# Edge layer of a graph network: products stored by input then tile, and message steps regrouped

## The edit

`prod` is stored by input and then tile, so that the halving transfer reads and writes one row of 8 x 4 x 48 numbers in each partition in place of four rows of 8 x 48. VectorE writes it, and TensorE reads it, through the new order. GpSimd weights gates and scalars in one product into a wider `z`, the gates ahead of the scalars; the waits follow, and `wg` goes. The second message step, which stood after tiles 2 and 3 of the second layer, now stands directly after the first step, behind tiles 0 and 1.

```diff
-        prod = sb("prod", [P, 2, HT, 16, OA])
+        prod = sb("prod", [P, 2, 16, HT, OA])
...
-        wg = sb("wg", [P, T, 8])
...
-        z = sb("z5", [P, 2, T, F])
+        z = sb("z5", [P, 2, T, 8 + F])
...
-                pool.dma_start(prod[:, h, :, 0:8, :].rearrange("p t u o -> p t (u o)"),
-                               prod[:, h, :, 8:16, :].rearrange("p t u o -> p t (u o)"),
+                pool.dma_start(prod[:, h, 0:8].rearrange("p u t o -> p (u t o)"),
+                               prod[:, h, 8:16].rearrange("p u t o -> p (u t o)"),
                                accum_op=ALU.add).then_inc(halved_a[h], 16)
...
-                edge_weight = weight_s[:, bass.ds(i * T, T)].unsqueeze(2).to_broadcast([P, T, 8])
+                edge_weight = weight_s[:, bass.ds(i * T, T)].unsqueeze(2).to_broadcast([P, T, 16])
                 pool.wait_ge(sumb_read, 2 * (i + 1))
-                if past(lo, 3):
-
-                    pool.wait_ge(z_done, i)
+                if past(lo, 4):
+
+                    pool.wait_ge(z_done, i - 1)
+                    pool.wait_ge(win_mm5, 2 * (i - 1))
                 pool.nop(nofuse=True)
-                pool.tensor_tensor(wg[:], th[:, b % 2, :, 8:16], edge_weight, ALU.mult).then_inc(weighted, 1)
-                if past(lo, 4):
-
-                    pool.wait_ge(win_mm5, 2 * (i - 1))
-                    pool.nop(nofuse=True)
-                pool.tensor_tensor(z[:, b % 2, :, 0:8], th[:, b % 2, :, 0:8], edge_weight, ALU.mult).then_inc(weighted, 1)
+                pool.tensor_tensor(z[:, b % 2, :, 0:16], th[:, b % 2], edge_weight, ALU.mult).then_inc(weighted, 1)
...
-                        mm = pe.matmul(p_suma[:, h * HT * OA:(h + 1) * HT * OA], ident[:], prod[:, h, :, u, :],
+                        mm = pe.matmul(p_suma[:, h * HT * OA:(h + 1) * HT * OA], ident[:], prod[:, h, u],
...
-                        mm = pe.matmul(p_win[q:q + F, 0:P], z[:, (b - 3) % 2, t], hot[:, (b - 3) % 2, t],
+                        mm = pe.matmul(p_win[q:q + F, 0:P], z[:, (b - 3) % 2, t, 8:8 + F], hot[:, (b - 3) % 2, t],
...
-                o = prod[:, h, t % HT:t % HT + 2]
+                o = prod[:, h, :, t % HT:t % HT + 2].rearrange("p u t o -> p t u o")
...
-                    dve.wait_ge(weighted, 2 * (i + 1))
-                    dve.tensor_tensor(z[:, r, :, 8:F].rearrange("p t (o k) -> p t k o", k=3), msg[:],
-                                      wg[:].unsqueeze(2).to_broadcast([P, T, 3, 8]), ALU.mult).then_inc(z_done, 1)
-                return [[one], [two], [three]]
+                    dve.wait_ge(weighted, i + 1)
+                    dve.tensor_tensor(z[:, r, :, 16:8 + F].rearrange("p t (o k) -> p t k o", k=3), msg[:],
+                                      z[:, r, :, 0:8].unsqueeze(2).to_broadcast([P, T, 3, 8]), ALU.mult).then_inc(z_done, 1)
+                return [[one, two], [], [three]]
...
-    w2 += [side_by_side(f2, 8, 0, 128, 256), side_by_side(f2, 8, 64, 192), side_by_side(f2, 8, 320)]
+    w2 += [side_by_side(f2, 8, 128, 0, 256), side_by_side(f2, 8, 192, 64), side_by_side(f2, 8, 320)]
```

More of the change, by code:

```diff
@@ L1095, in windows @@
                     if h == 0:
-                        pe.wait_ge(weighted, 2 * (i - 2))
+                        pe.wait_ge(weighted, i - 2)
                         pe.wait_ge(z_done, i - 2)
@@ L1204, in body @@
                     if past(lo, 4):
-                        act.wait_ge(weighted, 2 * (i - 3))
+                        act.wait_ge(weighted, i - 3)
                         act.wait_ge(z_done, i - 3)
```

## What the kernel has to compute

```python
s1 = concat(xs[:, :8], xd[:, :8])                  # E x 16
v1 = concat(xs[:, 8:], xd[:, 8:])                  # E x 16 x 3
w = mlp(emb, fc1_w1, fc1_w2)                       # Wss, Wvv, Wsv, Wvs: E x 16 x 8 each
vdot1 = einsum('euk,ek->eu', v1, sh1) / SQRT3
s_t = a1 * (einsum('eu,euw->ew', s1, Wss) + einsum('eu,euw->ew', vdot1, Wvv))
v_t = a1 * (einsum('eu,euw->ew', s1, Wsv)[:, :, None] * sh1[:, None, :] + einsum('euk,euw->ewk', v1, Wvs))
w2 = mlp(emb, fc2_w1, fc2_w2)                      # Ass, Avv, Bss, Bvv, Csv, Cvs: E x 8 x 8 each
scal, gates = ...                                  # from s_t and v_t, with Ass, Avv and Bss, Bvv
vecs = a2 * (einsum('eu,euw->ew', s_t, Csv)[:, :, None] * sh1[:, None, :] + einsum('euk,euw->ewk', v_t, Cvs))
edge_out = concat(tanh(scal), (vecs * tanh(gates)[:, :, None]).reshape(E, 24)) * norm[:, None]
out = segment_sum(edge_out, edge_dst)
```

## Where the time went without the edit

| what | before |
|---|---|
| median of 3 runs | 6591.05 us (6585.36 to 6591.33) |
| profiled execution, its time and its span | 6579.45 us, 6577.6 us |
| VectorE busy, whole span | 5175.0 us, 79% |
| TensorE matmuls busy | 4503.1 us, 68% |
| GpSimd busy | 4284.3 us, 65% |
| ScalarE busy | 2470.9 us, 38% |
| VectorE idle ahead of `in_b` (L1324), 200 batches in 2500 to 6400 us | 154.1 us, ended by the copy to `suma` |
| VectorE idle ahead of the first message step (L1376), same stretch | 72.3 us, ended by the copy to `cv` |
| VectorE idle ahead of L1358 and L1303, same stretch | 24.0 and 5.8 us |
| halving transfers of tiles 0 to 3 in two successive turns, issued at | 4012.43 and 4031.08 us |
| first message step (L1376) in the turn shown below | starts at 4018.74 us, 0.36 us long |
| GpSimd's two weighting products (L1015, L1020) in that turn | start at 4018.96 and 4019.22 us, 0.29 us each |

### One profiled run, no edit

How to read it: one execution, slowest core, us unless ns; L and a number is a source line. 1 busy time by engine, 2 the same in 40 slices (tenths; PEclk the granted TensorE clock), 3 DMA queues, 4 the chain that set the end, 5 groups by cost and what they waited for, 6 DMA issues and landing times. The chain is left out here.

```text
span 6577.6 us, 134316 instructions
## 1 busy us (share of the span) xinstructions
PE 4503.1 (68%) x29794; PEld 3585.5 (55%) x29794; DVE 5175.0 (79%) x13214; ACT 2470.9 (38%) x7406; POOL 4284.3 (65%) x4374
## 2 busy tenths in 40 slices
PE   3234444434334328888888888888888888888887
PEld 2122222222222227777777777777777777777776
DVE  3366565656565569999999999999999999999995
ACT  1000000000000005555555555555555555555553
POOL 4777777777777226666666666666666666666661
PEclk9866666666666659999999999999999999999997
DMA  4222222222222057777777777777777777777772
GB/s 104 42 63 60 60 60 59 60 60 62 60 61 57 15 125 145 144 146 146 147 143 148 143 144 146 144 148 144 144 145 144 147 143 149 144 149 144 145 147 59
DMA packets 788954, 739.18 MB, mean 112 GB/s; under 512 B 383640, under 2 KB 739736, under 8 KB 786552
## 3 DMA queue, kind: packets, MB, share of 16 engines
q0 software_dynamic: 326144, 384.48, 38.3%
q1 hardware_dynamic: 462376, 350.91, 19.4%
HBM read 313.61 MB, written 94.20 MB: 62 GB/s over the span
## 5 line engine op out<-in xcount | busy, mean ns | idle before, releaser
L976 POOL DMA_INDIRECT source<-table,idx_b x1664 | 1774.9, 1067 | 692.8 <-issue 476.2
L458 POOL DMA_INDIRECT rows<-table,idx_c x1664 | 1616.0, 971 | 573.5 <-issue 506.8
L1071 PE MATMUL p_suma<-prod,ident 128*128 128x192 f32 x6656 | 1400.2, 373 | 37.2 <-DMA prod<-prod 35.0
L1071 PEld LDWEIGHTS p_suma<-prod,ident 128*128 128x128 f32 x6656 | 1312.5, 223 | 117.9 <-DMA prod<-prod 88.4
L1086 PE MATMUL p_sumb<-prodb,ident 128*128 128x192 f32 x6656 | 1248.8, 331 | 157.9 <-DVE prodb L1288 157.4
L1086 PEld LDWEIGHTS p_sumb<-prodb,ident 128*128 128x128 f32 x6656 | 1119.0, 191 | 301.9 <-DVE prodb L1288 137.6
L1049 PE MATMUL p_w<-w_part,hid 96*128 96x512 bf16 (+1 forms) x3328 | 990.4, 366 | 339.4 <-DVE prodb L1365 218.4
L528 PE MATMUL win<-hot,rows 128*35 128x128 f32 x3328 | 651.8, 376 | 753.2 <-DVE hot L764 732.2
L528 PEld LDWEIGHTS win<-hot,rows 128*35 128x35 f32 x3328 | 501.9, 159 | 973.5 <-issue 612.8
L1310 DVE TENSOR_TENSOR prod<-p_w,v 128x384 f32<-128x384 f32 x1664 | 844.0, 550 | 0.0
L776 DVE TENSOR_TENSOR acc<-acc,win 35x128 f32 x1664 | 464.6, 279 | 468.2 <-issue 257.6
(11 more groups left out here) (174 smaller groups left out, 5055.0 us busy)
## 6 DMA issues: line engine op xcount, KB each, us to landing
prod<-prod POOLq DMA_DIRECT2D x416, 768.0 KB, 7.0
dst_row<-local_d SPq DMA_DIRECT2D x208, 512.0 KB, 5.5
hid<-hid_d SPq DMA_DIRECT2D x208, 384.0 KB
hid_d<-high SPq DMA_DIRECT2D x312, 128.0 KB
nodes<-parts_d SPq DMA_DIRECT2D x1664, 24.0 KB
rows<-table,idx_c POOLq DMA_INDIRECT x1664, 2.5
hid_d<-middle SPq DMA_DIRECT2D x208, 128.0 KB
source<-table,idx_b POOLq DMA_INDIRECT x1664
```

Source lines behind the costliest of these rows:

```text
L458: pool.indirect_dma_start(rows[:, s, t], None, table, bass.IndirectOffsetOnAxis(ap=idx_c[:, s, t:t + 1], axis=0)).then_inc(rows_landed[s][ ...
L976: pool.indirect_dma_start(source[:, b, t], None, table1, bass.IndirectOffsetOnAxis(ap=idx_b[:, b, t:t + 1], axis=0)).then_inc(source_lande ...
L1071: mm = pe.matmul(p_suma[:, h * HT * OA:(h + 1) * HT * OA], ident[:], prod[:, h, :, u, :], start=(u == 0), stop=(u == 7))
```

## Forecast, written ahead of the run

VectorE was taken to bound the edge layer at 19.5 us a batch, alternating with a transfer chain; half of 1.1 us freed plus half the transfer and sum gains gave 1.2 us a batch, 250 us: 6340 us, between 6230 and 6470.

## Timing with the edit

New time over old: 0.9688, so faster.

The kernel takes 6383.62 us (6383.29 to 6383.81, 4 runs) against 6589.51 us before: a ratio of 0.9688, with a 95% interval of 0.9672 to 0.9705. That is 206 us, or 206/208 = 0.99 us a batch. The profiled execution has a span of 6381.8 us against 6577.6.

What follows compares the result with a forecast made beforehand.

Steps and rivals of the forecast that it cites:

- That the step stood still because of `vr`: VectorE's second message step waits until GpSimd's product `vr` is through; moved, it frees 1415 ns a batch, 294 us.
- The cost that the move was to give back: The moved step must wait for the first step and stands beside GpSimd's weighting: some 0.3 us a batch, 62 us.
- That not all of the freed time would come through: VectorE also waits for `suma`; with the transfer unchanged only half of 1.1 us a batch counts, about 115 us (6476).
- the prediction's chain: Halving transfer 7.0 us, then 12.1 us from TensorE's sum to `in_b`: 19.1 us, alternating with VectorE's work.
- The gain from the transfer: The halving transfer in one row per partition lands sooner, by perhaps a microsecond; half of that counts.
- The faster sum on TensorE: The sum that took 4.55 us can take 2.76 if TensorE waits less ahead of it; half counts.
- The merged weighting: GpSimd's weighting in one product was claimed to be off the path; no gain of its own was given.
- The way to slower: `vr` moves earlier or meets another SBUF-only VectorE step; 1.4 us stall stays, 0.3 added: about 6655 us; slower 0.04.

## Review

### Why the prediction was right, and where it was off

**The main cause.** VectorE's second message step no longer runs beside GpSimd's product `vr`, and takes 457 ns in place of 1768. That frees 1.31 us of VectorE's time a batch, and the kernel gains 0.99 us a batch, 206 us. The second cause is that the freed time does not turn into a wait. With the step moved alone the kernel gained 83 us: VectorE's idle time ahead of `in_b` rose from 0.77 to 1.52 us a batch, as TensorE waited for a halving transfer. With the products stored so that this transfer moves one row per partition, it lands in 6.2 us in place of 7.0, and that idle time is 0.91. The change without the move brought 145 us, mostly through the same step: `vr` was through sooner, and the step took 1104 ns. So the two gains overlap: 83 and 145 make 228, and both together bring 206. Within the whole change the layout is worth 104 us and the move 57. The layout is not the only way to keep the freed time: with the step moved, the old layout and the transfer of tiles 4 to 7 issued ahead of the weighting, the kernel took 6378.59 us.

**That the step stood still because of `vr`** was right. With `vr` put later and the step left in its place, the step fell from 1768 to 346 ns, and the kernel took 6495.1 us against 6585.6. The cost that the move was to give back was put too high, at some 0.3 us a batch: the moved step takes 0.10 us more than a step of its shape, and VectorE idles 0.03 us ahead of it. The Trainium skill, in "SBUF — State Buffer", section "Who interferes with whom", says that a VectorE instruction with two inputs in SBUF contends with a GpSimd instruction that reads SBUF, and that one with at most one such input, outside certain modes, does not. The traces agree: the step adds two SBUF tiles and was held, while the multiplications out of PSUM beside `vr` took their usual 0.54 us.

**That not all of the freed time would come through** was right for the move with the old transfer, but the prediction's chain was the wrong one. It reckoned that the transfer of tiles 0 to 3, TensorE's run of work behind it and VectorE's work alternate, so that half of the freed time counts: 115 us for the move with the old transfer, 6476 us. The move alone gave 83 us, 6502. In the kernel before TensorE's multiplications did wait for the transfer of tiles 0 to 3 (all of 23.7 us, from 2500 to 6200 us), but the wait that took the rest was for the other transfer, that of tiles 4 to 7, which GpSimd issues behind the weighting and so behind ScalarE's copy to `cv`; with the move alone 93 of 98.6 us of that wait were for it, and VectorE's idle time ahead of `in_b` doubled from 0.77 to 1.52 us a batch. With that one transfer issued ahead of the weighting, and the old layout kept, the moved step gave 6378.6 us, as fast as the whole change. The prediction had this transfer nowhere in its sum, though its issue behind the weighting stood in the trace of before. Nor was it always half that counted: in the changed kernel with the step left in its old place the step was 0.66 us shorter, 138 us in 208 batches, and the kernel gained 145.

**The gain from the transfer** had the right sign and about the right size, but not for the reason given. Landing about a microsecond sooner, of which half counts, makes some 104 us. The landing came 0.8 us sooner, and with the old layout put back the changed kernel took 104 us longer. What went with it was the wait for the transfer of tiles 4 to 7, which the prediction's chain did not contain: TensorE's weight loads waited 0.89 us a batch for halving transfers with the old layout and 0.24 with the new one. That the sizes agree is in part luck. The prediction named the shorter issue only as a way to slower; it fell from 1421 to 985 ns, and with the step left in its old place it helped, as `vr` was through sooner and the step took 1104 ns and not 1768. The Trainium skill, in "DMA: Bandwidth & Descriptors", section "Why a DMA increments its semaphore by 16 and not by 1", says, where it speaks of transfers that other engines issue, that one descriptor moves one contiguous run of the last dimension. The trace counts packets, not descriptors, and agrees with that: they fell by 384, three for each of 128 partitions, in each of the 416 transfers.

**The faster sum on TensorE** (4.55 us becoming 2.76) came only in part. In a turn of the kernel after the first sum, that of tiles 0 to 3, still takes 4.52 us; over the page a matrix multiplication of the sums takes 354 ns on average, against 373. By the timelines from 2500 to 6200 us the first sum takes 3.4 us on average, against 4.0 in the kernel before and 3.6 with the step moved alone: about 0.5 us of the 1.8, most of it without the new layout.

**The merged weighting** was called off the path. It brought 14 us (6488.1 against 6502.2 with the old layout), little but not nothing. It stands ahead of the very transfer that TensorE waited for, which would explain it; this was not tried apart.

**The forecast as a whole**, 6340 with 6230 to 6470, held the measured 6383.6. The expected 250 us, 1.2 us a batch, was 206, 0.99: VectorE's busy time fell by 1.21 us a batch, and 0.2 us of that went into idle time on VectorE, whose rows with idle time (ahead of `in_b`, the first message step, the first multiplications and the steps that follow on one another) add up to 1.53 us a batch, against 1.32 before. The prediction had reached its 1.2 in another way, from half of 1.1 us freed on VectorE and 0.65 from the transfer and the sum. In the runs most of the freed time counted, and the transfer kept it from being lost. That the totals lie so near is in part luck. The way to slower, that another step would meet `vr` and be held, did not happen.

### What to carry to other kernels

A step that takes five times as long as another of its shape may be held by a neighbour, as it was here: look at what runs beside it, and move one of the two. Before counting the freed time, follow every transfer whose landing the next engines wait for back to its issue, and see what stands ahead of it in its queue; here one transfer issued behind an unrelated wait took 0.6 us a batch, and changing the order of two issues was worth as much (124 us) as the new layout (104). For a transfer inside SBUF, count its rows: here four rows per partition landed in 7.0 to 7.2 us and one in 6.2, and the issue took 1.42 and 0.98 us.

### What the runs showed of the hardware that was not expected

The hold seems to have begun before `vr` was at work. Recorded behind the issue of a transfer `vr` takes 1.42 us, and 0.88 us where nothing stands ahead of it, so some 0.55 us of the longer record is, by estimate, waiting. In the kernel before it is recorded from 4020.51 to 4021.93; at work for its last 0.88 us it would have begun at about 4021.05. The VectorE step, recorded from 4020.34, needs 0.35 us and would have been through by then; it ended at 4022.16. The Trainium skill, in "SBUF — State Buffer", section "Who interferes with whom", says that the order of issue decides who blocks. Two other meetings fit that by their recorded starts. With the step moved alone, the step (4010.22) took its 0.36 us and GpSimd's second weighting product (4010.31) 0.42 us, where it takes 0.29 in the kernel before; in the changed kernel the merged product came first (4016.11) and the step (4016.22) took 0.49. But beside `vr` the VectorE step was 0.17 us ahead by the records and still lost, so there they do not show that order; which of the two really came first is left open.

TensorE's clock still falls in some turns of the kernel after. The same 16 instructions of the first sum took 4.52 us from 4534.70 and 2.84 us from 4516.36. Windows over these two stretches (length, TensorE busy, granted clock, share of DMA, GB/s):

```profile
4534.70:4539.20 4.50, 4.50 (x18) 0.62 0.33 66
4516.36:4519.20 2.84, 2.84 (x19) 1.00 0.17 35
```

In the slow turn the clock was at its lower level, 1.2 GHz, for most of the stretch, and in the other at 2.4 GHz throughout. TensorE had waited 1.05 us for VectorE shortly ahead of the slow sum and 1.03 us ahead of the fast one, so that wait alone does not decide. What does was not tried.
